# x's high and low copies re-dealt between engines, one weight matmul more per tile, and ScalarE's table set loaded by hand

## What was changed

XS is gone. Its two products, and the one that used WC[:, 1] alone, become three matmuls on XH with WC, whose upper 64 partitions are zero: 16 matmuls to a main tile where there were 15. VectorE and GpSimd no longer write XS. XH's lower half is copied by GpSimd (just ahead of its subtraction) and not by ScalarE. ScalarE's table set is loaded by hand: one set for all functions but the square root, which loads its own and then puts the common one back. ScalarE's order in a slot was KT, three x copies, SZ, WT, rest; it is KT, x copy, WT, SZ, x copy, rest.

```diff
-HI = 3
+HI = 2
+TABLES = "natural_log_exp_and_others"
...
-        WC = sb("WC", [P, 2, P], f32r)
+        WC = sb("WC", [P, 3, P], f32r)
...
-        XS = sb("XS", [P, CR, W], f32r)
...
     # GpSimd, at a piece
-                    pool.wait_ge(hi_made, HI * n + 1)
+                    if q % 3 == 0:
+                        pool.wait_ge(x_loaded[q // 3], x_count[b, q // 3])
+                    if b > 0:
+                        pool.wait_ge(sums_made, (b - 1) * TPB + PIECE_FREE[q] + 1)
+                    nc.gpsimd.tensor_copy(XH[0:C, lines], XF[:, lines]).then_inc(lo_made, 1)
+                    pool.wait_ge(lo_made, LO * n + 1)
                     nc.gpsimd.tensor_tensor(XL[0:C, lines], XF[:, lines], XH[0:C, lines].bitcast(f32),
                                             ALU.subtract).then_inc(lo_made, 1)
-                    nc.gpsimd.tensor_copy(XS[0:C, lines_s.start - 2:lines_s.stop - 2], XF[:, lines_s, 0:W]).then_inc(lo_made, 1)
...
     # ScalarE, tables
+            nc.scalar.preload_act_table_set(TABLES)
...
+                nc.scalar.preload_act_table_set("sqrt_and_others")
                 nc.scalar.activation(FEAT[:, 1, :, lo:hi], DX[:, :, 0:hi - lo], ACT.Sqrt).then_inc(slope_done, 1)
+                nc.scalar.preload_act_table_set(TABLES)
...
     # ScalarE, in a slot
-                    nc.scalar.activation(XH[0:C, lines], XF[:, lines], ACT.Copy).then_inc(hi_made, 1)
                     nc.scalar.activation(XL[C:P, lines], XF[:, lines], ACT.Copy).then_inc(hi_made, 1)
-                    nc.scalar.activation(XH[C:P, above - 1:q * PSL + PSL - 1], XF[:, above:q * PSL + PSL],
-                                         ACT.Copy).then_inc(hi_made, 1)
+                if s + 1 in S.conv:
+                    n = S.conv_no[S.conv[s + 1]]
+                    act.wait_ge(turned, n)
+                    if n > 2:
+                        act.wait_ge(conv_made, n - 2)
+                    nc.scalar.activation(WT[:, n % 2], TP[:], ACT.Copy).then_inc(wt_made, 1)
                 m = S.tile_at(s - 1)
                 if m is not None:
...
                     nc.scalar.activation(SU[:, m % 2], PX[m % 2][C:P, :], ACT.Copy).then_inc(upper_read, 1)
-                if s + 1 in S.conv:
...
-                    nc.scalar.activation(WT[:, n % 2], TP[:], ACT.Copy).then_inc(wt_made, 1)
+                if piece is not None:
+                    nc.scalar.activation(XH[C:P, above - 1:q * PSL + PSL - 1], XF[:, above:q * PSL + PSL],
+                                         ACT.Copy).then_inc(hi_made, 1)
...
     # VectorE, at a piece
-                    nc.vector.tensor_copy(XS[C:P, into], XF[:, lines, 1:1 + W]).then_inc(right_made, 1)
...
     # TensorE, end of a main tile
-                nc.tensor.matmul(acc[:], WC[:, 0], XS[:, o:o + 2], start=False, stop=False)
-                nc.tensor.matmul(acc[:], WC[:, 1], XH[:, o + 2:o + 4, 2:2 + W], start=False,
-                                 stop=True).then_inc(sums_made, 1)
+                for dc in range(3):
+                    last = nc.tensor.matmul(acc[:], WC[:, dc], XH[:, o + 2:o + 4, dc:dc + W], start=False, stop=(dc == 2))
+                last.then_inc(sums_made, 1)
```

More of the change, by code:

```diff
@@ L318, in program @@
         lo_made = sem("lo_made")
-        right_made = sem("right_made")
         sums_made = sem("sums_made")
@@ L441, in load_x @@
                     sp.wait_ge(lo_made, LO * k)
-                    sp.wait_ge(right_made, k)
                 else:
@@ L634, in _ @@
                     lines = slice(q * PSL, q * PSL + PSL)
-                    lines_s = slice(max(2, q * PSL), q * PSL + PSL)
-                    pool.wait_ge(hi_made, HI * n + 1)
+                    if q % 3 == 0:
[4 more added lines that the diff above has]
+                    pool.wait_ge(lo_made, LO * n + 1)
                     nc.gpsimd.tensor_tensor(XL[0:C, lines], XF[:, lines], XH[0:C, lines].bitcast(f32),
                                             ALU.subtract).then_inc(lo_made, 1)
-                    nc.gpsimd.tensor_copy(XS[0:C, lines_s.start - 2:lines_s.stop - 2], XF[:, lines_s, 0:W]).then_inc(lo_made, 1)
                 b = S.block_at(s, LOGITS_AT + 1)
@@ L833, in _ @@
                                      (WB[C:P, :, cols], 3, banks[0][0:C, 3 * C:6 * C]),
-                                     (WC[0:C, 0:1, cols], 6, banks[1][0:C, 0:C]),
-                                     (WC[C:P, 0:1, cols], 7, banks[1][0:C, C:2 * C]),
-                                     (WC[0:C, 1:2, cols], 8, banks[1][0:C, 2 * C:3 * C])):
+                                     (WC[0:C, :, cols], 6, banks[1][0:C, 0:3 * C])):
                     src = src.rearrange("p (t m) -> p t m", m=C)
@@ L1102, in main @@
                     pe.wait_ge(lo_made, LO * n)
-                    pe.wait_ge(right_made, n)
                 if m >= 2:
```

## The computation

```python
xg = x.mean(axis=1, keepdims=True)                       # x: (4, 64, 256, 256) f32
gx, gy = conv(xg, sobel_x, pad=1), conv(xg, sobel_y, pad=1)
slope = jnp.sqrt(gx * gx + gy * gy + 1e-06)
terrain = jnp.tile(concat([xg, slope, gx / (slope + 1e-06), gy / (slope + 1e-06)]), (1, C, 1, 1))
h = lrelu(bn_eval(conv(terrain, tfp_w1, tfp_b1), bn1_g, bn1_b))
flow_pref_logits = conv(h, tfp_w2, tfp_b2)               # 8 channels
cur = flow_pref_logits
for _ in range(3):
    w = softmax(cur, axis=1)
    d = lrelu(bn_eval(conv(concat([w, flow_pref_logits]), fuc_w1, fuc_b1, pad=1), bn2_g, bn2_b))
    cur = cur + conv(d, fuc_w2, fuc_b2)
final_fw = softmax(cur, axis=1)
convergence = sigmoid(calculate_inflow(final_fw))        # one map
entropy = -sum(final_fw * log(final_fw + 1e-08), axis=1) / log(8)
potential = conv(x, carver_w, carver_b, pad=1)           # 3x3, 64 -> 128 channels
gully, ridge = split(potential, 2, axis=1)
fused = conv(concat([x, convergence * gully, entropy * ridge]), fusion_w, fusion_b)
return x + fused
```

## Where the time went without the edit

| | |
|---|---|
| time, median of 3 runs | 3415.07 us (3411.3 to 3418.63) |
| profiled execution: its time / its span | 3404.24 us / 3402.4 us |
| TensorE matmul busy (88% of the span) | 3000.3 us, 13504 instructions |
| VectorE busy (76%) | 2602.8 us |
| ScalarE busy (75%) | 2543.1 us |
| GpSimd busy (53%) | 1810.4 us |
| chain that ended last, by engine | PE 28%, ACT 27%, DVE 24%, issue 19% |
| mean granted TensorE clock | 0.982 of full speed |

### Profiler output for the unedited kernel

The page is one execution under the profiler, slowest core; times in us unless marked ns, Lnnn a source line. Parts: engine busy times, 40 slices in busy tenths (PEclk is TensorE's granted clock), DMA queues, the critical chain, the costliest instruction groups (busy, mean ns, idle before and its releaser), DMA issues.

```text
span 3402.4 us, 46981 instructions
## 1 busy us (share of the span) xinstructions
PE 3000.3 (88%) x13504; PEld 2042.6 (60%) x13504; DVE 2602.8 (76%) x4573; ACT 2543.1 (75%) x4079; POOL 1810.4 (53%) x2624
## 2 busy tenths in 40 slices
PE   0567998999989999899989999999998999999888
PEld 0233666666666666666656666666666666666666
DVE  5145778888887888888787788788888887887877
ACT  1357787787878877877877887788788778877775
POOL 4545556555655556555565555555554444444443
PEclk9789999999999999999999999999999999999999
DMA  5313554555545555555555555455544444443564
GB/s 149 99 51 90 123 130 113 131 120 123 130 113 123 129 128 119 121 123 123 127 117 123 127 122 125 115 123 129 128 98 98 110 97 101 108 110 90 113 137 102
DMA packets 282446, 394.38 MB, mean 116 GB/s; under 512 B 32416, under 2 KB 257296, under 8 KB 257520
## 3 DMA queue, kind: packets, MB, share of 16 engines
q1 hardware_dynamic: 280800, 388.82, 48.6%
q10 hardware_dynamic: 1392, 2.55, 0.2%
HBM read 278.84 MB, written 69.21 MB: 102 GB/s over the span
## 4 chain that ended last, share of the span: by engine, by line
PE 28%; ACT 27%; DVE 24%; issue 19%; DMA 1%; POOL 1%; ACTq 1%; SPq 0%; DVEq 0%; POOLq 0%
PE PP L1112 9%; DVE XS L964 5%; PE CP L1047 5%; ACT XH L745 4%; DVE T L876 4%; DVE PX L879 4%; ACT XH L747 4%; PE HP L1061 4%; PE PP L1114 3%; ACT XL L746 3%; DVE D L900 3%; ACT SZ L754 2%; DVE MX L951 2%; ACT WT L760 2%; ACT L766 2%
## 5 line engine op out<-in xcount | busy, mean ns | idle before, releaser
L637 POOL TENSOR_TENSOR XL<-XO,XH 64x774 fp32r<-64x774 f32 x384 | 711.0, 1852 | 1150.8 <-ACT XH L745 730.8
L1112 PE MATMUL PP<-XL,WA 128*128 128x512 f32 x4608 | 1161.4, 396 | 0.0
L1112 PEld LDWEIGHTS PP<-XL,WA 128*128 128x128 f32 x4608 | 872.2, 189 | 193.9 <-issue 1.0
L1047 PE MATMUL CP<-WT,K 128*128 128x512 f32 x1024 | 571.7, 641 | 130.0 <-ACT LC L776 114.2
L937 DVE TENSOR_TENSOR XO<-PX,SZ 64x512 f32<-64x512 f32 x512 | 350.1, 684 | 285.0 <-ACT SZ L754 276.9
L754 ACT ACTIVATE SZ<-PX 64x512 f32<-64x512 f32 x512 | 305.1, 596 | 332.3 <-DVE PX L879 323.3
L1114 PE MATMUL PP<-XH,WB 128*128 128x512 f32 x1536 | 443.5, 397 | 0.0
L876 DVE SCALAR_TENSOR_TENSOR T<-PP,cbias,CB 128x512 f32<-128x512 f32 x512 | 377.8, 738 | 71.5 <-PE PP L1116 61.0
L879 DVE SCALAR_TENSOR_TENSOR PX<-PX,VEC,T 128x512 f32<-128x512 f32 x512 | 388.5, 759 | 18.1
L1047 PEld LDWEIGHTS CP<-WT,K 128*128 128x128 f32 x1024 | 169.9, 192 | 367.7 <-issue 330.6
L760 ACT ACTIVATE WT<-TP 128x512 f32<-128x512 f32 x512 | 306.3, 598 | 63.8 <-PE TP L1093 52.3
(11 more groups left out here) (150 smaller groups left out, 4559.1 us busy)
## 6 DMA issues: line engine op xcount, KB each, us to landing
CB<-ce_maps SPq DMA_DIRECT2D x256, 512.0 KB, 6.5
XO<-in_x SPq DMA_DIRECT2D x120, 576.0 KB, 5.6
out<-XO SPq DMA_DIRECT2D x128, 512.0 KB, 4.4
XC<-in_x SPq DMA_DIRECT2D x112, 512.0 KB, 3.9
HW<-E SPq DMA_DIRECT2D x512, 56.0 KB, 1.9
HW<-E SPq DMA_DIRECT2D x512, 7.5 KB, 2.0
HL<-LE SPq DMA_DIRECT2D x128, 56.0 KB, 1.9
LC<-in_x SPq DMA_DIRECT2D x5, 1024.0 KB, 12.2
```

What stands on the lines that cost most here:

```text
L637: nc.gpsimd.tensor_tensor(XL[0:C, lines], XF[:, lines], XH[0:C, lines].bitcast(f32), ALU.subtract).then_inc(lo_made, 1)
L1047: nc.tensor.matmul(CP[:], K1[:, 1 if tile[0] == "lc" else 0, :], WT[:, n % 2], start=True, stop=True).then_inc(conv_made, 1)
L1112: nc.tensor.matmul(acc[:], WA[:, tap], XL[:, o + dr:o + dr + 2, dc:dc + W], start=(tap == 0), stop=False)
```

## Timing with the edit

Faster: a run takes 4.1% less time than it did.

The changed kernel takes 3272.22 us (median of 4 runs, 3271.23 to 3279.71) against 3414.84 us before (median of 4 runs): a ratio of 0.9587, 95% interval 0.9569 to 0.9605.

A forecast was written before the change was run, and what follows sets the result against it. The prediction took TensorE to set the pace, held up by ScalarE. From 3415 us it added 119 us for matmuls and took off 150 us of idle time: 3384 us, between 3325 and 3445 us.

The forecast's parts named there:

- TensorE sets the pace, and what holds it up is ScalarE.: Steady part: TensorE busy 369.24 of 400 us; 24 of its 31 us idle are two waits ending with ScalarE.
- what is taken away: In 400 us: 62 us of ScalarE's XH copies and table loads, and 41.4 us of VectorE's XS.
- 512 of them add 119 us, all on the path.: Main tiles on TensorE: one added matmul per tile, about 0.23 us each, costs its full length, 119 us.
- Some 60% of the idle to go, 150 us of 246.: TensorE's waits for LC and D: lighter ScalarE slots remove 150 us of about 246 us idle in all.
- What stays is the handing over between three engines inside a slot.: Within a slot: the TensorE idle time left after the change comes from handovers among three engines; TensorE about 92% busy.
- ScalarE's gain of about 1 us per slot: ScalarE's removed copies and table loads, 62 of 318 us, or about 1 us a tile, against TensorE's waits.
- The order.: ScalarE's slot: WT ahead of SZ stops ScalarE holding the next small convolution behind VectorE's sums; no separate size given.
- The table loads.: ScalarE's automatic table loads: 20.6 us in the 400 us stretch, counted within the 62 us taken away.

## Afterwards

### Why the prediction was wrong

The direction was right, but both terms of the sum were mis-sized, the cost of the added matmuls (119 us) and the idle time that would go (150 us), and both to the same side. The main cause of the gain: ScalarE and VectorE were relieved of work that had made TensorE wait. With ScalarE's removed work alone put back into the changed kernel (the copy of x's high part and the automatic table loads) it took 3390.03 us in place of 3272.22, 118 us more; with VectorE's removed copy alone put back 3337.5 us, 65 us more. Together that is 183 us, and the relief as a whole was worth 176 us: the kernel before with the three new matmuls alone took 3448.44 us. The two shares are rough: VectorE was busy for 218 us less than in the changed kernel in the first of these runs, and for 143 us more than in the kernel before in the second.

| | engines loaded as before | engines relieved | the relief |
|---|---|---|---|
| 15 matmuls to a tile | 3414.84 us | 3178.02 us (one matmul left out) | 237 us |
| 16 matmuls to a tile | 3448.44 us | 3272.22 us | 176 us |
| the added matmul | 34 us | 94 us | |

So the change is 34 us of cost and 176 us of relief if the matmul is added first, or 237 us of relief and 94 us of cost if it is added last. No order gives the prediction's 119 and 150.

- **"TensorE sets the pace, and what holds it up is ScalarE."** Half right. In the kernel before, TensorE was busy 88% but the chain that ended last was only 28% TensorE, with 27% ScalarE and 24% VectorE: no single engine set the pace, a ring of three did. That number stood on the profile's page and the prediction did not use it. VectorE's copy put back cost the 65 us above, which the prediction named among what is taken away but gave no share of its own.
- **"512 of them add 119 us, all on the path."** This step failed. The matmul's price was right: it raised TensorE's busy time by 115 us when it was added alone. But it was not all on the path: the time rose by 34 us, since 72 us of TensorE's idle time (402 to 330 us) went away under it. Only with the other engines relieved did a matmul cost nearly its price, 94 us for 512.
- **"Some 60% of the idle to go, 150 us of 246."** This step was mis-sized. TensorE's idle time fell by 204 us over the span. The 246 us were eight times the 31 us of a steady 400; in that stretch it fell to 3.1 us, and from 400 to 3000 us from 187 to 19 us, both by 90%.
- **"What stays is the handing over between three engines inside a slot."** It did not stay. Once the other engines had slack, it was they that waited: VectorE stood 263 us for the main sums, where it had been 61, and ScalarE 454 us ahead of its copies WT and SZ together, where it had been 376 (the two changed places in its order, so only their sum compares). By the prediction's own numbers ScalarE's gain of about 1 us per slot was as long as TensorE's waits (0.8 and 1.4 us each); it then took only 60% of the idle time, and no row gave that share.
- **The order.** The prediction gave the new order of ScalarE's copies, WT (which the next small convolution waits for) ahead of SZ (which waits for VectorE), a part in the gain. With the old order alone put back, the changed kernel took 3268.63 us against 3272.22: none that can be measured there. Beside the old loads it was not run; the two loads put back singly under the new order already add up to the whole relief.
- **The table loads.** They were counted by their length alone. Put back alone, 164 us of loads cost 73 us, or 0.45 us for each us, while the remaining 45 us of ScalarE's 118 go with 321 us of copies, 0.14 us for each us (worked out as the difference, and VectorE's and GpSimd's times changed with it). The waits show a reason: one of the two loads of a block stands ahead of LC, which the small convolution waits for, and with the loads back this wait rose from 20.6 to 60.5 us, 40 of TensorE's 48 us of new idle time. The other stands ahead of KT, and there TensorE's wait did not rise (12.2 and 11.6 us), so what that load costs is open. The Trainium skill, "ScalarE: Activation LUTs", section "What ACT_TABLE_LOAD costs", gives 1283 ns for the load and some 1380 ns for a drain with it. This trace has 1283 ns for every load, and agrees; of the drain it shows nothing, as ScalarE was idle for only 1.1 us in all ahead of the 64 loads at each of the two places, and in the time line the instruction behind a load began 0.01 or 0.02 us after it.
- **The sum again, with what was measured:** 3415 - 204 + 70 = 3281 us, within 9 us of the time. This is an account of the two profiled executions and no test of the cause; the 9 us are there because the profiled execution of the kernel before was 10 us quicker than its median. In these terms the added matmuls were priced 49 us too high and the idle time that went 54 us too low. TensorE's busy time rose by 70 and not by 115 us, and the likely reason is that the busy figure itself holds short waits. The same 14016 matmuls show 3070.8 us (the changed kernel), 3068.5 (the old order back), 3097.4 (VectorE's copy back), 3100.7 (ScalarE's work back), 3101.0 (automatic loads back) and 3115.0 us (the kernel before with the matmuls alone). In the kernel before, one matmul is drawn 0.39 us long from 1002.56 us on and the next one starts at 1002.79, 0.23 us later, so a stop would hide about 0.16 us, an estimate from these two.

### What to carry to other kernels

Here an engine was busy 88% of the time but held only 28% of the chain that ended last, and work added to it was cheap (34 us for 115 us of work) while relief of the others was worth much (176 us). In such a case price both against the ring, not against the busiest engine, and take the busiest engine's own work as the floor that relief can reach. The length of an instruction says little about its worth; look at what stands right behind it in its engine's order and who waits for that. When relief per slot is as long as the waits it meets, hold it possible that they vanish rather than shrink: here 90% of them did in the steady part.

### What the runs showed of the hardware that was not expected

VectorE lost 331 us of copies but only 125 us of busy time. The missing 206 us came back as longer instructions. Two rows of the kernel before, and the same two after (count, busy us, mean ns, idle before); the shortest of each still took 424 ns:

```profile
L953 DVE TENSOR_TENSOR E<-CUR,MX 128x256 f32<-128x256 f32 x192 | 84.5, 440 | 6.6
L979 DVE TENSOR_TENSOR LN<-LN,WW 128x256 f32<-128x256 f32 x64 | 27.3, 426 | 2.0
```

```profile
L955 DVE TENSOR_TENSOR E<-CUR,MX 128x256 f32<-128x256 f32 x192 | 196.9, 1026 | 6.6
...
L970 DVE TENSOR_TENSOR LN<-LN,WW 128x256 f32<-128x256 f32 x64 | 66.5, 1039 | 2.0
```

The time line of the changed kernel shows with what they fell together:

```profile
1721.97 0.82 POOL L637 CAST XH<-XO 64x774 fp32r<-64x774 f32 x1
1722.19 0.88 DVE L970 TENSOR_TENSOR LN<-LN,WW 128x256 f32<-128x256 f32 x1
1722.87 1.92 POOL L639 TENSOR_TENSOR XL<-XO,XH 64x774 fp32r<-64x774 f32 x1
...
1723.56 1.27 DVE L973 TENSOR_SCALAR IN<-IN 128x32 f32<-128x32 f32 x1
```

An instruction of 0.43 us took 0.88 us and ended 0.28 us after GpSimd's copy, and one whose mean was 0.19 us in the kernel before took 1.27 us and ended with GpSimd's subtraction, at 1724.8. As far as two overlaps can show it, with GpSimd's ends rough in a profile, this agrees with the Trainium skill, "SBUF — State Buffer", section "SBUF: two separate sides": the port pair that VectorE and GpSimd share is an exclusive lock, held for the whole instruction, and a VectorE operation takes part in it when it runs in a two-port mode, or when it has two inputs in SBUF and GpSimd's instruction reads SBUF. The first of the two above has two inputs in SBUF, and both GpSimd instructions read SBUF; whether the second ran in a two-port mode the trace does not show. GpSimd's load was the same (1810 and 1818 us); what changed was that it made XH's copy and not one of XS, and when it ran, as it no longer waited for ScalarE's copy (731 us of waits for it before, none after). With ScalarE's work put back and VectorE still without its copy, GpSimd waited again, the two rows were 438 and 449 ns, and VectorE was busy 2259 us. With VectorE's copy put back and GpSimd not waiting for ScalarE, they were 935 and 1208 ns, and VectorE was busy 2746 us. So the lengthening goes with what GpSimd runs and when, and not with the absence of VectorE's own copy. What these 206 us cost in time was not isolated. TensorE's idle time in the steady part leaves little room for it, 19 us of 2600, beside the short stops that its busy time may hide.
